# Loading the contexts of the later batch elements between the weights, with new orders on all engines

**Profiler page.** How to read it: one execution, slowest core, us unless ns; L and a number is a source line. 1 busy time by engine, 2 the same in 40 slices (tenths; PEclk the granted TensorE clock), 3 DMA queues, 4 the chain that set the end, 5 groups by cost and what they waited for, 6 DMA issues and landing times.

```text
span 263.1 us, 5031 instructions
## 1 busy us (share of the span) xinstructions
PE 231.0 (88%) x1708; PEld 168.1 (64%) x1708; DVE 193.0 (73%) x475; ACT 123.2 (47%) x273; POOL 112.7 (43%) x196
## 2 busy tenths in 40 slices
PE   4950079999999899999999999889999999999982
PEld 4840048587878685586776676566766756766860
DVE  6650008979799998799699795996968988447661
ACT  3860006977725235624624407364357563563330
POOL 4420006999999542631341332351513425523340
PEclk9995559999999999999999999999999999999998
DMA  6999922112100000000000000000010101010121
GB/s 255 403 375 397 402 97 82 42 40 72 50 2 0 1 2 0 2 0 4 0 0 2 5 0 0 2 0 2 0 44 1 40 2 40 2 40 0 42 81 41
DMA packets 6649, 16.93 MB, mean 64 GB/s; under 512 B 992, under 2 KB 992, under 8 KB 5856
## 3 DMA queue, kind: packets, MB, share of 16 engines
q1 hardware_dynamic: 6336, 16.60, 17.0%
q10 hardware_dynamic: 288, 0.01, 0.1%
HBM read 14.51 MB, written 2.10 MB: 63 GB/s over the span
## 4 chain that ended last, share of the span: by engine, by line
PE 64%; DVE 16%; SPq 7%; DMA 5%; issue 5%; ACT 0%; DVEq 0%
PE bank L1464 34%; PE bank L1455 5%; DVE NM L1086 5%; DMA ct<-in_ctx_t 5%; PE bank L1591 5%; PE bank L1604 5%; PE bank L1525 4%; PE bank L1574 4%; SPq L264 3%; PE bank L1618 2%; PE bank L1518 2%; PE bank L1512 2%; PE bank L1596 1%; DVE H L971 1%; DVE X L1026 1%
## 5 line engine op out<-in xcount | busy, mean ns | idle before, releaser
L646 ACT ACTIVATE PT<-bank 128x512 f32<-128x512 f32 x64 | 33.2, 604 | 33.1 <-PE bank L1596 33.1
L1086 DVE TENSOR_REDUCE NM<-bank 128x4 f32<-128x512 f32 x64 | 40.3, 680 | 0.8 <-PE bank L1574 0.8
L1525 PE MATMUL bank<-wkv,ct 128*128 128x256 f32 x64 | 17.2, 416 | 19.8 <-DMA ct<-in_ctx_t 17.7
L386 POOL TENSOR_TENSOR ve<-mv,eps_t 128x1 f32<-128x1 f32 x32 | 6.6, 206 | 59.1 <-DVE mv L1007 59.1
L586 ACT ACTIVATE XN<-X,shift,rstd 128x512 f32<-128x512 f32 x32 | 25.9, 813 | 8.0 <-POOL shift L388 7.7
L1026 DVE SCALAR_TENSOR_TENSOR X<-bank,small,X 128x512 f32<-128x512 f32 x24 | 17.9, 746 | 14.7 <-PE bank L1464 13.9
L1525 PEld LDWEIGHTS bank<-wkv,ct 128*128 128x128 f32 x64 | 12.7, 208 | 21.9 <-DMA ct<-in_ctx_t 17.9
L399 POOL TENSOR_TENSOR X<-X,gbias 128x512 f32<-128x512 f32 x16 | 20.5, 1288 | 12.5 <-ACT XN L586 12.5
L1464 PE MATMUL bank<-wo_s,HC 128*128 128x512 f32 x96 | 24.5, 404 | 0.4 <-issue 0.4
L1464 PE MATMUL bank<-wq_s,H 128*128 128x512 f32 x96 | 24.5, 404 | 0.2 <-issue 0.2
L1464 PE MATMUL bank<-w_s,H 128*128 128x512 f32 x96 | 24.2, 401 | 0.0
(11 more groups left out here) (142 smaller groups left out, 467.1 us busy)
## 6 DMA issues: line engine op xcount, KB each, us to landing
X<-in_x SPq DMA_DIRECT2D x8, 256.0 KB, 15.7
ct<-in_ctx_t SPq DMA_DIRECT2D x8, 256.0 KB, 4.1
C<-in_ctx SPq DMA_DIRECT2D x8, 256.0 KB, 4.6
out<-X SPq DMA_DIRECT2D x8, 256.0 KB, 2.0
PT<-in_lora_a SPq DMA_DIRECT2D x1, 1024.0 KB, 7.7
w_raw<-in_w SPq DMA_DIRECT2D x1, 1024.0 KB, 10.0
PT<-in_lora_b SPq DMA_DIRECT2D x1, 1024.0 KB, 12.0
wq_raw<-in_wq SPq DMA_DIRECT2D x1, 1024.0 KB, 15.4
```

Source lines behind the costliest of these rows:

```text
L646: act.activation(PT[:, 2 * (n % TILES) + n // TILES], bank_of(f"S2_{s}_{n}")[:], ACT.Exp).then_inc(on["exp1_done"], 1)
L1086: dve.tensor_reduce(NM[:, s % 2, gp, :, 2 * m:2 * m + 2].rearrange("p g r -> p r g"), bank_of(f"S1_{s}_{n}")[:].rearrange("p (r g t) -> p ...
L1525: mm = pe.matmul(bank[:, 0:2 * P], ct[:, s % TBUF, c], wkv[:, c], start=(c == 0), stop=(c == KC - 1))
```

**Starting point.**

| | before |
|---|---|
| time, median of 3 | 265.63 us |
| profiled execution, time / span | 264.86 us / 263.1 us |
| TensorE matmul busy | 231.0 us (88%) |
| VectorE busy | 193.0 us (73%) |
| ScalarE / GpSimd busy | 123.2 us (47%) / 112.7 us (43%) |
| HBM read / written | 14.51 MB / 2.10 MB |
| TensorE busy and granted clock, 0 to 10 us | 6.48 us of 10, clock 1.00 |
| 10 to 20 us | 6.78 us of 10, clock 0.93 |
| 20 to 30 us | 0.00 us of 10, clock 0.50 |
| 30 to 35 us | 0.48 us of 5, clock 0.50 |
| 35 to 40 us | 5.00 us of 5, clock 0.60 |
| 40 to 80 us | 39.74 us of 40, clock 1.00 |
| 100 to 200 us | 97.53 us of 100, clock 1.00 |
| 200 to 263 us | 55.63 us of 63, clock 0.98 |
| SyncE starts to issue the load of `wq` | 8.66 us |

**Computes.**

```python
# x, ctx: (8, 128, 512)
x = x + tanh(g_xattn[0]) * xattn0(ctx, ctx, layernorm(x))       # no weights: softmax over the context, no heads
x = x + tanh(g_ffn[0])   * ffn0(layernorm(x))                   # x @ kernel + bias + LoRA by element + shared LoRA
x = x + tanh(g_xattn[1]) * xattn1(layernorm(x), ctx, ctx, pos)  # 32 heads, 8 key/value heads, RoPE, Wq Wk Wv Wo
x = x + tanh(g_ffn[1])   * ffn1(layernorm(x))                   # x @ W_base.T + b_base + 8 gated low-rank experts
```

**Modification.** The loads are put in another order on the same queue. The first LoRA weight goes ahead of the third x and context; `wq` goes ahead of the two biases; the contexts of elements 3, 4 and 5 move from behind all weights to places between them (3 behind `wq`, 4 behind the biases and x of element 4, 5 behind the expert weights and ahead of x of elements 6 and 7). Nothing is loaded more or less, and the buffers are as before, so the waits in front of the context loads stay, at their new places. The orders of work of GpSimd, ScalarE, VectorE and TensorE, the list of PSUM banks and the order in which the normalized tiles take their buffers are written anew. No operation is added, removed or changed in shape. Of the diff, the loads are shown whole, of each engine the first part.

```diff
--- before
+++ after
...
@@ -285,34 +286,34 @@
             load_x(1)
             load_context_turned(1)
             load_context(1)
+            sp.dma_start(lora_a_nat, lora_a).then_inc(on["lora_a_in"], 16)
             load_x(2)
             load_context_turned(2)
             load_context(2)
-            sp.dma_start(lora_a_nat, lora_a).then_inc(on["lora_a_in"], 16)
             sp.dma_start(shared_ab[:], shared).then_inc(on["shared_in"], 16)
             sp.dma_start(w0_raw[:], w0).then_inc(on["w0_in"], 16)
             sp.dma_start(lora_b_t, lora_b).then_inc(on["lora_b_in"], 16)
+            sp.dma_start(wq_raw[:], wq).then_inc(on["wq_in"], 16)
+            load_x(3)
+            load_context_turned(3)
+            load_context(3)
             sp.dma_start(gbias[:, 0], bias0.unsqueeze(0).to_broadcast([P, D])).then_inc(on["bias_in"], 16)
             sp.dma_start(gbias[:, 1], b_base.unsqueeze(0).to_broadcast([P, D])).then_inc(on["bias_in"], 16)
-            sp.dma_start(wq_raw[:], wq).then_inc(on["wq_in"], 16)
-            load_x(3)
             load_x(4)
+            load_context_turned(4)
+            load_context(4)
             sp.dma_start(wo_raw[:], wo).then_inc(on["wo_in"], 16)
             load_x(5)
             sp.dma_start(wb_raw[:], w_base).then_inc(on["w_base_in"], 16)
             sp.dma_start(ag_s[:], moe_a).then_inc(on["moe_a_in"], 16)
             sp.dma_start(mb_raw[:], moe_b).then_inc(on["moe_b_in"], 16)
+            load_context_turned(5)
+            load_context(5)
             load_x(6)
             load_x(7)
-            load_context_turned(3)
-            load_context(3)
-            load_context_turned(4)
-            load_context(4)
-            load_context_turned(5)
-            load_context(5)
             load_context_turned(6)
+            load_context(6)
             load_context_turned(7)
-            load_context(6)
             load_context(7)
             store(0)
             store(1)
...
@@ -417,99 +418,99 @@
             ln_scale(0, 0)
             ln_scale(0, 1)
             k_add(0)
+            k_add(1)
             ln_scale(0, 2)
-            k_add(1)
             k_add(2)
             ln_scale(1, 0)
-            k_add(3)
+            w0_low(0)
+            w0_low(1)
             ln_scale(1, 1)
-            w0_low(0)
+            ln_scale(0, 3)
+            w0_low(2)
             bias_by_gate(0)
-            w0_low(1)
+            w0_low(3)
             add_bias(1, 0)
-            w0_low(2)
-            w0_low(3)
-            ln_scale(0, 3)
+            add_bias(1, 1)
             wq_low(0)
-            ln_scale(1, 2)
             ln_scale(0, 4)
             ln_scale(0, 5)
             wq_low(1)
             wq_low(2)
             ln_scale(2, 0)
             wq_low(3)
-            add_bias(1, 1)
+            bias_by_gate(1)
...
@@ -668,172 +669,166 @@
 
             normalize(0, 0)
             rope_trig()
+            gates_tanh()
             xt0_copy(0)
-            gates_tanh()
             normalize(0, 1)
+            key_blocks(0)
             value_heads(0)
-            key_blocks(0)
+            value_heads(1)
             exp0(0)
-            value_heads(1)
+            aeff_high(0)
             xt0_copy(1)
             normalize(0, 2)
+            value_heads(2)
+            exp0(1)
+            aeff_high(1)
             key_blocks(1)
-            value_heads(2)
+            w0_high(0)
+            normalize(1, 0)
+            w0_high(1)
+            aeff_high(2)
+            beff_high(0)
+            hi_of_transposed("XT1", 0)
             xt0_copy(2)
-            exp0(1)
-            aeff_high(0)
-            normalize(1, 0)
-            value_heads(3)
-            aeff_high(1)
-            w0_high(0)
-            hi_of_transposed("XT1", 0)
-            normalize(1, 1)
-            w0_high(1)
             w0_high(2)
             w0_high(3)
-            exp0(2)
-            aeff_high(2)
...
@@ -1156,282 +1157,282 @@
             masks()
             max_selectors()
             ln_moments(0, 0)
+            rope_angles()
             gate_select()
-            rope_angles()
             ln_moments(0, 1)
             rope_signs()
             threshold_bias()
             k_products(0)
-            ln_moments(0, 2)
             k_products(1)
             max0(0)
+            ln_moments(0, 2)
+            probabilities0(0)
+            aeff_low(0)
             key_blocks_low(0)
-            probabilities0(0)
             k_products(2)
+            max0(1)
             residual(0, 0)
+            probabilities0(1)
             ln_moments(1, 0)
-            max0(1)
-            key_blocks_low(1)
-            probabilities0(1)
-            aeff_low(0)
-            k_products(3)
-            residual(0, 1)
-            ln_moments(1, 1)
+            aeff_low(1)
             w0_add(0)
             w0_add(1)
-            aeff_low(1)
             w0_add(2)
+            residual(0, 1)
+            w0_add(3)
+            ln_moments(1, 1)
+            ln_moments(0, 3)
+            lo_of_transposed("XT1", 0)
+            aeff_low(2)
+            beff_low(0)
+            key_blocks_low(1)
+            ln_moments(0, 4)
+            aeff_low(3)
+            k_products(3)
+            lo_of_transposed("XT1", 1)
...
@@ -1637,173 +1638,173 @@
             keys_values(0)
             normalized(0, 0)
             keys_values(1)
+            keys_on_rows(0)
             scores0(0)
-            keys_on_rows(0)
+            lora_a_effective(0)
+            normalized(0, 1)
             keys_values(2)
-            normalized(0, 1)
+            scores0(1)
+            context0(0)
+            lora_a_effective(1)
+            shared_product()
             keys_on_rows(1)
-            context0(0)
-            scores0(1)
+            context0(1)
+            lora_a_effective(2)
+            lora_b_effective(0)
             normalized(0, 2)
-            lora_a_effective(0)
+            normalized(1, 0)
             keys_values(3)
-            context0(1)
-            shared_product()
-            lora_a_effective(1)
-            normalized(1, 0)
+            lora_a_effective(3)
+            normalized(1, 1)
+            lora_b_effective(1)
             scores0(2)
-            lora_a_effective(2)
-            keys_values(4)
-            normalized(1, 1)
-            lora_b_effective(0)
-            lora_a_effective(3)
-            context0(2)
-            lora_b_effective(1)
+            normalized(0, 3)
             lora_down(0)
             ffn0(0)
-            normalized(0, 3)
             ffn0_lora(0)
-            normalized(1, 2)
             scores0(3)
+            normalized(0, 4)
+            context0(2)
             ffn0(1)
-            normalized(0, 4)
             ffn0_lora(1)
             normalized(2, 0)
+            context0(3)
             scores0(4)
             normalized(0, 5)
-            context0(3)
+            normalized(1, 2)
             queries(0)
+            keys_values(4)
             scores0(5)
-            normalized(0, 6)
             normalized(2, 1)
             context0(4)
             normalized(1, 3)
-            scores0(6)
             queries_to_rows(0)
+            context0(5)
             queries(1)
             scores_for_max(0, 0)
-            context0(5)
             lora_down(1)
...
```

More of the change, by code:

```diff
@@ L50 @@
[L50 to L59, removed]
@@ L440, in _ @@
             wq_low(3)
-            add_bias(1, 1)
+            bias_by_gate(1)
+            ln_scale(1, 2)
+            w_base_low(0)
             add_bias(1, 2)
-            bias_by_gate(1)
-            ln_scale(0, 6)
+            k_add(3)
+            wo_low(0)
             ln_scale(2, 1)
             ln_scale(1, 3)
-            wo_low(0)
             q_add(0)
             add_bias(1, 3)
-            w_base_low(0)
+            wo_low(1)
+            wo_low(2)
             ln_scale(1, 4)
-            w_base_low(1)
+            wo_low(3)
@@ L453, in _ @@
             add_bias(1, 4)
             q_add(1)
+            ln_scale(1, 5)
+            ln_scale(0, 6)
             ln_scale(0, 7)
+            w_base_low(1)
+            ln_scale(2, 2)
+            add_bias(1, 5)
             w_base_low(2)
             w_base_low(3)
[L458 to L463, removed]
             ln_scale(2, 3)
             q_add(2)
+            k_add(4)
             ln_scale(1, 6)
@@ L467, in _ @@
             add_bias(1, 6)
+            outputs_lo(0)
+            q_add(3)
             ln_scale(2, 4)
-            k_add(4)
             ln_scale(1, 7)
+            ln_scale(2, 5)
             add_bias(1, 7)
-            q_add(3)
-            outputs_lo(0)
-            ln_scale(2, 5)
+            k_add(5)
+            outputs_lo(1)
+            q_add(4)
             ln_scale(3, 0)
-            k_add(5)
-            q_add(4)
             add_bias(3, 0)
-            outputs_lo(1)
+            outputs_lo(2)
@@ L480, in _ @@
             ln_scale(2, 6)
+            k_add(6)
+            ln_scale(2, 7)
             ln_scale(3, 1)
```

(417 more changed lines are left out.)

224 lines of the change are left out of this document (87 added, 137 removed).

**Estimate beforehand.** The prediction took TensorE to bound the kernel, busy 231.0 of 263.1 us. The wait of 17.7 us less losses of 4 and 4.7 gave 9 us saved, so 256.6 us, range 251 to 261.5.

**Effect.** Run time went down by 6.1%.

The changed kernel takes 249.15 us (median of 4, 248.2 to 250.74), the kernel before 265.58 us in the same measurement. The ratio is 0.9388, 95% interval 0.9337 to 0.9438: 16.4 us less. The profiled execution took 250.74 us with a span of 248.9 us.

A forecast was written before the change was run, and what follows sets the result against it.

The forecast's parts named there:

- The main cause: TensorE's 17.7 us wait for the transposed context of element 3, 16.8 to 34.5 us; removing it whole was the ceiling.
- The landing time: Context of element 3 lands at about 24.1 us, so its keys and values begin near 24.3 instead of 34.5 us.
- The first loss term: TensorE still stands some 4 us between 17 and 24 us, for the second LoRA weight and then the context.
- about 6 us of work: LoRA, score and transpose work on TensorE, before behind the wait, now ordered ahead of it on landed data.
- The second loss term: Estimated 4.7 us for later weights landing and being split before their products, and other engines keeping pace with TensorE.
- The slow clock behind the wait: TensorE still runs part of the work at clock 0.50, where eight products take 3.78 instead of 1.95 us.
- The way to the other side: Short waits through the 200 nearly full us cost 6%, 12 us, giving 268.6 us; slower had chance 0.06.

**Why the prediction was wrong: right mechanism, loss terms too large.**

The prediction was 256.6 us, range 251 to 261.5, faster; measured were 249.15 us.

**The main cause is the one forecast.** TensorE, which bounds the kernel, stood for 17.7 us, from 16.8 to 34.5 us, waiting for the transposed context of element 3 behind the weights in the one load queue. That wait is gone. With the new load order alone the kernel took 254.42 us (11.7 us less) with a wait of 3.8 us left; with the new engine orders alone 261.04 us (5.1 us less) with a wait of 11.0 us left. The two savings add to 16.8 us, against 16.4 us measured for both together; the second has an interval of 3.4 to 6.4 us, so they add within that. The load order makes the context land at about 24 us; the engine orders put other work ahead of its use. Of the three contexts only that of element 3 counts: with those of elements 4 and 5 back behind all weights the kernel took 249.52 us. What the moves of the first LoRA weight and of `wq` do by themselves was not tried.

**The landing time was right.** The prediction read it off the landing of `wq` before the change, up to which the queue had carried the same bytes: 24.1 us. In the kernel with the new load order alone the products began at 23.95 us. The Trainium skill, page "DMA: Bandwidth & Descriptors", section "Queues, rings and completion order", says that each DMA engine consumes descriptors in the order of the ring. The trace agrees: equal bytes in the queue gave landings within 0.2 us of each other. The load was issued only at 14.77 us, behind a wait for its buffer, but the DMA engines were busy all the time (share 1.03 from 13 to 20 us), so this late issue cost nothing.

**The first loss term failed: "TensorE will still stand for some 4 us between 17 and 24 us".** Measured: no wait on a load in this stretch, neither on the second LoRA weight nor on the context. The prediction had both numbers that forbid this: the context comes 10.2 us earlier, and about 6 us of work is moved ahead of it. From 16.8 to 24.3 us there are 7.5 us to fill; 6 us of work leave 1.5 us, not 4. The 6 us held: with the new engine orders alone TensorE stopped at 25.2 us, 18.6 us after its first product (6.64 us), with the old ones 12.95 us after it (7.20 to 20.15 us), 5.6 us less. The one piece it did not foresee closed even that: TensorE began 0.77 us later (7.11 against 6.34 us) and ran its first products more slowly (the first eight in 3.75 instead of 1.97 us, the four and eight behind them 1.2 us slower together). So it came to the context at 25.61 us, at least 1.8 us after it had landed (issued at 15.15 us, and no load of `ct` took over 8.7 us). The late start and the slow products were no saving: they only stand where the wait would have stood. This is read from the traces; no run had the fast start with the new orders.

**The second loss term failed too: 4.7 us for slow clock, late weight splits and the pace of the other engines.** It was the estimate of the sum that no row carried. In the medians all losses together are 17.7 less 16.4, or 1.3 us, where the prediction had 8.7. The granted clock stayed at 1.00 through the old hole, and the eight products there took 1.89 us. The first product with a split weight began at 33.54 instead of 51.64 us, with no wait in front of it. From 35 to 230 us TensorE was idle for 5.0 us (195 less 189.97 busy), 4.5 before (195 less 190.46). What was paid in the profiled executions is 0.8 us at the start, 0.5 us there, 0.5 us more idle time behind 230 us (6.8 against 6.3) and 1.0 us more busy time; with 17.0 us less idle time around the old hole (0.79 us against 17.74) this closes the 14.2 us between the spans of 263.1 and 248.9 us. In the sum of the prediction, 17.7 less 1.5 us alone gives 249.4 us. That this comes so near to 249.15 is in part luck: the wait of 1.5 us did not occur, other losses stood in its place, and they come to 1.3 us in the medians and to 2.8 in the traces.

**The slow clock behind the wait is gone, but no gain from it shows.** Behind the 17.7 us of idle time the granted clock was 0.50, and the eight products took 3.78 us; with the wait gone they took 1.89. With the load order alone, 3.8 us of waiting were enough for 3.78 us again. One would expect the saved 1.9 us in the time too. But with the new engine orders alone, where these products took 3.66 us behind a wait of 11.0 us, the rest of the span from their start on was 223.2 us; in the changed kernel it was 223.3. There the other engines had 11.0 us to get ahead, which may have made up for it; this was not tried. The Trainium skill, page "TensorE: Matmul & The Clock Gate", section "What's actually happening", calls the slow level the default that activity releases; the rows agree: the clock stood at 0.50 behind idle time and at 1.00 in the busy stretch.

**The way to the other side did not come about.** Short waits in the 200 nearly full us would have had to grow by 12 us; TensorE is busy 97.00 us of the 100 between 100 and 200 us, 97.53 before. The GpSimd chain of weight splits and norms, which stands on the chain of waits from 23.6 us on in the changed kernel, did not give the context several us of room either: with the context of element 3 put behind one more weight, TensorE waited 1.42 us for it at once.

**What to carry to other kernels.**

When one engine is nearly full behind a single long wait, as here, begin with the whole wait as the gain, and subtract only what a row carries: the new landing time less the time at which the engine arrives with the work that is now ahead of it. A load's landing time can be read off another load that had the same bytes ahead of it in the same queue, as long as the DMA engines stay busy until its turn. A load that must wait for its buffer holds everything behind it in the queue, so look at its place and the consumer's order together: with the new load order and the old engine orders the queue stood from 20.3 to 29.5 us at such a load. Here TensorE waited for none of the loads behind it.

**What the runs showed of the hardware.**

In the trace of before TensorE idled 2.02 us for `wkv` behind the warm-up transposes, and the next eight products took 1.97 us. In the traces of the changed kernel and of the four variants it idled 2.31 to 2.87 us there, and they took 3.67 to 3.75 us. So 0.3 to 0.9 us more of waiting came with about 1.8 us more in the products behind it, and in the kernel with the new load order alone the same chain of work reached the context at 20.15 instead of 16.8 us. The rows of these stretches give the granted clock as 1.00 all the same, here of before, the wait and the products behind it:

```profile
4.30:6.30 2.00, 0.03 (x1) 0.00 (x0) 1.76 (x11) 0.50 (x1) 1.01 (x3) 1.00 1.00 374
6.30:8.10 1.80, 1.76 (x8) 1.58 (x9) 1.03 (x4) 1.77 (x4) 0.00 (x0) 1.00 1.04 355
```

And of the changed kernel:

```profile
4.30:7.00 2.70, 0.03 (x1) 0.00 (x0) 2.30 (x12) 1.22 (x2) 1.01 (x3) 1.00 0.98 286
7.10:10.80 3.70, 3.69 (x9) 2.88 (x10) 1.01 (x5) 2.72 (x5) 1.01 (x3) 1.00 1.05 426
```

At 1.00 for both, the record of the clock does not show what the lengths of the products show. The Trainium skill, page "TensorE: Matmul & The Clock Gate", Part 1, warns that the records of clock events in traces have been seen unreliable; here the lengths are the better witness. They also show that the wait need not be what slowed the products. From the timeline of before, the warm-up transposes and the first transposes behind the products:

```profile
1.78 2.55 PE L1473 MATMUL bank<-ident 128*128 128x128 f32 x11
8.14 0.60 PE L1455 MATMUL bank<-ident,XN 128*128 128x128 f32 x4
```

Both are transposes of 128x128. One of the first kind took 418 ns, one of the second 273 ns. The warm-up transposes took 417 to 421 ns (median) in all six traces, so TensorE was slow ahead of the wait in each of them. In the trace of before it was at full speed when it resumed at 6.34 us; in that of the changed kernel the four transposes at 10.66 us still took 1.06 us instead of 0.60. There is one trace of each kernel. Whether the difference belongs to the kernels or to these executions, and what decides it, stays open. What made `wkv` land later (5.3 us after its issue against 4.6, from the same place in the queue) was not tried.
